# A decoder layer on one core: one written-out order for TensorE, with the scores and the values of two head pairs next to each other

### Which function is being tuned?

```python
def reference(x, ctx, ...):
    h = rmsnorm(layernorm(x)) * norm_scale
    q, k, v = (einsum('bsd,dhe->bshe', h, w) for w in (wq, wk, wv))       # 16 heads of 64
    weights = softmax(einsum('bqhd,bkhd->bhqk', q * 64 ** -0.5, k))
    x = x + einsum('bqhe,hed->bqd', einsum('bhqk,bkhd->bqhd', weights, v), w_out) + b_out
    qp, kp, vp = layernorm(x) @ Wq.T + bq, ctx @ Wk.T, ctx @ Wv.T + bv
    x = x + softmax(qp @ kp.T * 128 ** -0.5) @ vp @ Wo.T + bo
    f = relu(quant_linear(layernorm(x), w1, b1))                          # uint8 rows, int8 weights
    return x + quant_linear(f, w2, b2)                                    # the scales are maxima over all of x
```

### Which lines change?

All places, indices and bank roles of `step` go away. Each engine gets a function `first`, `mid` and `last` with its own written-out order and its own waits; seven PSUM banks are handed to products one by one; side tasks have semaphores of their own. The products are those of before. On TensorE the scores of two pairs stand behind each other in most places, and so do the values. A middle batch on TensorE, cut:

```diff
-            def step(kind, b, parity, i, j):
-                g = b * PAIRS + j
-                pe.wait_ge(prob_done, 2 * g + 1)
-                turn_probs(2 * j % 8, turned_in(kind, j, 0))
-                if ahead(kind, j, 4):
-                    project_qk((j + 4) % PAIRS, ..., q_banks[j % 2])
-                if task := side_at(kind, j, 0):
-                    side(kind, b, 1 - parity, i, task)
-                ...
-                    project_out((j - 2) % PAIRS)
-                turn_probs(2 * j % 8 + 1, turned_in(kind, j, 1))
-                ...
-                    values((j - 1) % PAIRS, (slot, slot + 1), 1 - parity if j == 0 else parity)
-                if task := side_at(kind, j, 1):
-                    side(kind, b, 1 - parity, i, task)
-                ...
-                    scores((j + 1) % 2)
-                if task := side_at(kind, j, 2):
-                    side(kind, b, 1 - parity, i, task)
+            def mid(b, p, i):
+                values(7, 1 - p, banks[2])
+                turn_context(1 - p, banks[6], ct_raw)
+                project_out(6)
+                turn_probs(0, banks[3])
+                turn_probs(1, banks[2])
+                project_out(7)
+                project_qk(4, p, banks[5])
+                turn_probs(2, banks[1])
+                turn_probs(3, banks[6])
+                project_values(3, p, banks[0])
+                project_values(2, p, banks[3])
+                pe.wait_ge(exp_done, b * H + 6)
+                pe.wait_ge(pT_done, b * H + 3)
+                scores(3, banks[4], banks[1])
+                pe.wait_ge(q_lo_done, b * PAIRS + 5)
+                scores(4, banks[6], banks[2])
+                pe.wait_ge(v_done[2], b + 1)
+                values(0, p, banks[0])
+                values(1, p, banks[5])
+                ...
+                scores(5, banks[6], banks[5])
+                ...
+                values(2, p, banks[0])
+                values(3, p, banks[2])
+                scores(6, banks[4], banks[6])
+                scores(7, banks[0], banks[1])
+                ...
+                values(4, p, banks[5])
+                values(5, p, banks[6])
+                scores(0, banks[0], banks[2])
+                scores(1, banks[5], banks[4])
+                ...
+                scores(2, banks[0], banks[4])
+                values(6, p, banks[5])
```

VectorE and ScalarE get matching orders. GpSimd, whose order was fixed by `step` (root, then scaling), gets one where a scaling may come ahead of a wait for a root's input; and VectorE no longer waits inside `statistics` and `normalise`:

```diff
-            def statistics(k, src, n):
+            def statistics(k, src):
                 for t in range(QT):
-                    last = nc.vector.bn_stats(stats[k][:, t, :], src[t])
-                last.then_inc(ln_stats[k], 1)
-                dve.wait_ge(ln_stats[k], n)
+                    done = nc.vector.bn_stats(stats[k][:, t, :], src[t])
+                done.then_inc(ln_stats[k], 1)
@@ GpSimd @@
-                if prepare and j == 1:
-                    inverse_root(0, b + 2)
-                if cross and j == 2:
-                    root_of_moments(1, b)
-                if more_scores:
-                    pool.wait_ge(rinv_done, 2 * g + 5)
-                    scale_probs((2 * j + 4) % 8)
+            def mid(b, p, i):
+                pool.wait_ge(rinv_done, b * H + 5)
+                scale_probs(4)
+                pool.wait_ge(ln_mv[1], b)
+                root_of_moments(1, b)
+                pool.wait_ge(rinv_done, b * H + 6)
+                scale_probs(5)
+                pool.wait_ge(ln_veps[0], b + 2)
+                inverse_root(0, b + 2)
+                scale_probs(6)
+                ...
```

More of the change, by code:

```diff
@@ L91, in decoder_layer @@
     LAST = B - 1
[L94 to L116, removed]
     def wait(eng, sem, value):
@@ L381, in ahead @@
[L381 to L399, removed]
+        x_rinv_done = sem("x_rinv_done")
@@ new lines, in decoder_layer @@
+        xw_raw = sem("xw_raw")
+        xw_hi_done = sem("xw_hi_done")
+        xw_free = sem("xw_free")
+        xe_raw = sem("xe_raw")
+        xe_free = sem("xe_free")
+        th_raw = sem("th_raw")
+        ht_hi_done = sem("ht_hi_done")
+        ht_lo_done = sem("ht_lo_done")
+        w_raw = [sem(f"w_raw{k}") for k in range(4)]
+        v_done = [sem(f"v_done{k}") for k in range(4)]
+        ct_raw = sem("ct_raw")
+        ct_hi_done = sem("ct_hi_done")
+        ct_lo_done = sem("ct_lo_done")
@@ new lines, in project_out, with project_values, turn_normed @@
+                done.then_inc(acc_raw, 1)
+            def project_values(quarter, vp, bank):
+                t, half = quarter // 2, quarter % 2
+                rows, cols = slice(t * P, (t + 1) * P), slice(half * 512, half * 512 + 512)
+                three_passes(bank[:], ht_hi[:, vp, rows], ht_lo[:, vp, rows], wv_hi[:, cols], wv_lo[:, cols]
+                             ).then_inc(w_raw[quarter], 1)
+            def turn_normed(normed, bank, done):
+                for t in range(QT):
+                    turned = nc.tensor.transpose(bank[:, t * P:(t + 1) * P], normed[:, t, :], ident[:])
+                turned.then_inc(done, 1)
@@ new lines, in turn_cross_probs, with weigh_context @@
+            def turn_cross_probs(t, bank):
+                for kt in range(CT):
+                    turned = nc.tensor.transpose(bank[:, kt * P:(kt + 1) * P], x_prob[:, t, kt * P:(kt + 1) * P], ident[:])
+                turned.then_inc(px_raw[t], 1)
+            def weigh_context(bank):
+                passes = ((c_rows_hi, x_pT_hi), (c_rows_lo, x_pT_hi), (c_rows_hi, x_pT_lo))
+                for kt in range(CT):
+                    for n, (rows, probs) in enumerate(passes):
+                        done = nc.tensor.matmul(bank[:, 0:S], rows[:, kt, :], probs[:, kt].rearrange("p t q -> p (t q)"),
+                                                start=(kt == 0 and n == 0), stop=(kt == CT - 1 and n == 2))
+                done.then_inc(u_raw, 1)
@@ L630, in keep_warm, with cross_out @@
+            def cross_out(bank):
+                for t in range(QT):
+                    done = nc.tensor.matmul(bank[:, t * D:(t + 1) * D], uT[:, t * P:(t + 1) * P], e_sb[:],
+                                            start=True, stop=True)
+                done.then_inc(ox_raw, 1)
             def keep_warm(count, lhs, rhs, dst):
@@ new lines, in last @@
+            def last():
+                pe.wait_ge(pT_done, 112)
+                values(7, 0, banks[6])
+                pe.wait_ge(q_lo_done, 60)
+                turn_probs(0, banks[3])
+                pe.wait_ge(o_done, 55)
+                project_out(6)
+                project_qk(4, 1, banks[5])
+                pe.wait_ge(o_done, 56)
+                project_out(7)
+                pe.wait_ge(exp_done, 117)
+                pe.wait_ge(load_c[0], 64)
+                turn_context(0, banks[0], ct_raw)
+                pe.wait_ge(prob_done, 114)
+                turn_probs(1, banks[1])
+                project_values(3, 1, banks[6])
+                pe.wait_ge(prob_done, 115)
+                pe.wait_ge(q_lo_done, 61)
+                turn_probs(2, banks[5])
+                pe.wait_ge(exp_done, 118)
+                scores(3, banks[4], banks[2])
+                pe.wait_ge(pT_done, 114)
+                pe.wait_ge(v_done[3], 8)
+                scores(4, banks[6], banks[1])
+                pe.wait_ge(ct_lo_done, 7)
+                pe.wait_ge(prob_done, 116)
+                turn_probs(3, banks[0])
+                project_values(2, 1, banks[3])
+                pe.wait_ge(pT_done, 115)
+                project_qk(5, 1, banks[5])
+                pe.wait_ge(pT_done, 116)
+                turn_normed(xn2, banks[0], xt_raw)
+                pe.wait_ge(exp_done, 119)
+                project_qk(6, 1, banks[4])
+                pe.wait_ge(v_done[2], 8)
+                values(0, 1, banks[3])
+                pe.wait_ge(q_lo_done, 62)
+                values(1, 1, banks[5])
+                pe.wait_ge(o_done, 57)
+                scores(5, banks[2], banks[3])
+                pe.wait_ge(prob_done, 117)
+                pe.wait_ge(xt_lo_done, 7)
+                turn_probs(4, banks[0])
+                pe.wait_ge(q_lo_done, 63)
+                project_values(1, 1, banks[4])
+                pe.wait_ge(exp_done, 121)
+                project_qk(7, 1, banks[6])
+                pe.wait_ge(o_done, 58)
+                pe.wait_ge(prob_done, 118)
+                turn_probs(5, banks[5])
+                project_out(0)
+                pe.wait_ge(pT_done, 117)
+                pe.wait_ge(prob_done, 119)
+                turn_probs(6, banks[0])
+                pe.wait_ge(prob_done, 120)
+                pe.wait_ge(v_done[1], 8)
+                turn_probs(7, banks[4])
+                pe.wait_ge(exp_done, 123)
+                cross_queries(banks[2])
+                project_out(1)
+                pe.wait_ge(pT_done, 118)
+                values(2, 1, banks[1])
+                pe.wait_ge(exp_done, 124)
+                scores(6, banks[3], banks[5])
+                pe.wait_ge(o_done, 59)
+                pe.wait_ge(q_lo_done, 64)
```

(337 more changed lines are left out.)

1350 lines of the change are left out of this document (894 added, 456 removed).

### What does the profiler show before the change?

One profiled execution on the slowest core, in us unless ns is written; L12 is line 12 of the kernel. 1 busy time (PEld: TensorE's weight loads), 2 busy tenths in 40 slices (PEclk: granted clock), 3 DMA queues, 4 the chain that ended last, 5 costly groups with the idle time before them and its releaser, 6 DMA issues.

```text
span 378.9 us, 9147 instructions
## 1 busy us (share of the span) xinstructions
PE 370.8 (98%) x3045; PEld 287.8 (76%) x3045; DVE 318.5 (84%) x769; ACT 258.1 (68%) x808; POOL 176.1 (46%) x202
## 2 busy tenths in 40 slices
PE   7999999999999999999999999999999999999996
PEld 7778877888778887788777887788787877776533
DVE  4898889879898889878988889878987988876895
ACT  4876667766777577766677667766776678735665
POOL 2665445555464545545564446635455435521000
PEclk9999999999999999999999999999999999999998
DMA  7500000001000100001000100000000100000003
GB/s 241 162 16 2 2 0 2 3 1 43 2 3 0 43 0 0 0 0 42 0 0 0 42 0 0 0 10 31 0 0 0 28 2 2 2 2 0 2 0 111
DMA packets 7190, 7.50 MB, mean 20 GB/s; under 512 B 1280, under 2 KB 5120, under 8 KB 7168
## 3 DMA queue, kind: packets, MB, share of 16 engines
q1 hardware_dynamic: 6736, 6.69, 5.7%
q10 hardware_dynamic: 432, 0.52, 0.5%
HBM read 6.16 MB, written 1.05 MB: 19 GB/s over the span
## 4 chain that ended last, share of the span: by engine, by line
PE 83%; DVE 7%; ACT 4%; issue 3%; DMA 1%; POOL 1%; ACTq 0%; POOLq 0%; DVEq 0%
PE o_bank L509 15%; PE turned_bank L500 14%; PE score L490 13%; PE acc_bank L516 7%; PE side_bank L459 4%; PE q_bank L459 3%; PE q_bank L461 3%; PE q_bank L460 3%; PE side_bank L460 3%; PE side_bank L461 3%; PE side_bank L570 3%; PE side_bank L632 2%; ACT prob L805 2%; DVE negmax L985 2%; PE side_bank L563 2%
## 5 line engine op out<-in xcount | busy, mean ns | idle before, releaser
L1377 POOL TENSOR_TENSOR prob<-prob,rinv 128x512 f32<-128x512 f32 x128 | 133.0, 1041 | 146.4 <-DVE rinv L989 146.4
L805 ACT ACTIVATE prob<-score,negmax 128x256 f32<-128x256 f32 x248 | 115.1, 474 | 37.1 <-DVE negmax L985 35.5
L992 DVE COPY pT<-turned_bank 128x512 f32<-128x512 f32 x124 | 84.2, 679 | 14.0 <-PE turned_bank L500 12.4
L985 DVE TENSOR_REDUCE negmax<-score 128x2 f32<-128x512 f32 x124 | 84.4, 681 | 2.7 <-PE score L490 0.7
L500 PE MATMUL turned_bank<-ident,prob 128*128 128x128 f32 x496 | 76.8, 277 | 0.3 <-DVE pT L992 0.2
L509 PE MATMUL o_bank<-pT,v_sb 128*64 128x256 f32 x504 | 68.3, 392 | 0.0
L500 PEld LDWEIGHTS turned_bank<-ident,prob 128*128 128x128 f32 x496 | 56.4, 141 | 8.4 <-POOL prob L1377 0.7
L805 ACT ACTIVATION_READ_ACCUMULATOR prob<-score,negmax 128x1 f32 x248 | 50.9, 205 | 0.0
L977 DVE TENSOR_TENSOR q_lo<-q_bank,q_hi 128x512 fp32r<-128x512 f32 x63 | 43.4, 688 | 8.3 <-ACT q_hi L796 6.7
L509 PEld LDWEIGHTS o_bank<-pT,v_sb 128*64 128x64 f32 x504 | 30.5, 136 | 19.7 <-issue 9.0
L490 PE MATMUL score<-q_hi 64*128 64x256 f32 x248 | 41.6, 330 | 0.2
(11 more groups left out here) (252 smaller groups left out, 665.1 us busy)
## 6 DMA issues: line engine op xcount, KB each, us to landing
c_sb<-in_ctx_dram SPq DMA_DIRECT2D x8, 256.0 KB, 2.7
x_sb<-in_x_dram SPq DMA_DIRECT2D x8, 128.0 KB, 2.4
out_dram<-xn_all SPq DMA_DIRECT2D x4, 256.0 KB, 2.2
big<-in_L_attn_wk_dram ACTq DMA_DIRECT2D x2, 256.0 KB, 4.7
big<-in_L_attn_wq_dram SPq DMA_DIRECT2D x2, 256.0 KB, 4.9
big<-in_L_attn_wv_dram SPq DMA_DIRECT2D x2, 256.0 KB, 5.9
wo_sb<-in_L_attn_w_out_dram SPq DMA_DIRECT2D x1, 512.0 KB, 6.9
w_sb<-in_L_ffn_w_dram SPq DMA_DIRECT2D x2, 256.0 KB, 4.4
```

The lines of the kernel that those rows point to most:

```text
L805: last = nc.scalar.activation(prob[:, slot, t, :], banks[r][:, t * S:(t + 1) * S], ACT.Exp, bias=negmax[:, slot, t:t + 1], scale=1.0, accu ...
L985: nc.vector.tensor_reduce(negmax[:, slot], banks[r][:].rearrange("p (t k) -> p t k", k=S), X_AXIS, ALU.max, negate=True).then_inc(max_done, 1)
L992: nc.vector.tensor_copy(pT[:, slot].rearrange("p k q -> p (k q)"), bank[:]).then_inc(pT_done, 1)
L1377: nc.gpsimd.tensor_tensor(prob[:, slot], prob[:, slot], rinv[:, slot].unsqueeze(2).to_broadcast([P, QT, S]), ALU.mult).then_inc(prob_done, 1)
```

### How long did it take before?

| | |
|---|---|
| median of 3 runs | 381.24 us |
| profiled execution, its own time | 380.68 us |
| its span | 378.9 us |
| granted TensorE clock, mean | 0.997 |
| PE busy | 370.8 us, 98% |
| DVE (VectorE) busy | 318.5 us, 84% |
| ACT (ScalarE) busy | 258.1 us, 68% |
| POOL (GpSimd) busy | 176.1 us, 46% |
| PE's share of the chain that ended last | 83% |
| projection of the first batch to the end of the attention | about 11 to 340 us |

### What was predicted before the run?

The prediction took TensorE to bound the attention: fewer shape changes save 15.6 us in six middle batches and 4 us in the first and last, 361.6 us at best; about 5 us return as waits, giving 367 us, between 359 and 376.

### Faster or slower?

The edit hardly moved the run time (+0.49%).

| | before | changed |
|---|---|---|
| median | 381.28 us (16 runs) | 383.25 us (16 runs) |
| ratio to before, 95% interval | | 1.0049 [1.0036, 1.0062] |
| profiled execution, its own time | 380.68 us | 382.25 us |
| its span | 378.9 us | 380.4 us |
| PE busy | 370.8 us, 98% | 354.7 us, 93% |

What follows compares the result with a forecast made beforehand.

Steps and rivals of the forecast that it cites:

- The freer GpSimd order alone is worth little.: GpSimd's freer order in the attention: by itself worth little, as GpSimd is busy only 22.69 of 43.00 us.
- each change between whole-array and half-array products costs TensorE about 0.2 us: Attention on TensorE: each switch between whole-array and half-array (64 rows or 64 columns) products costs about 0.2 us.
- the count falls from 27 to 14 in a middle batch: TensorE's shape changes in a middle batch: thirteen fewer at 0.2 us, 2.6 us a batch, 15.6 us in six.
- a batch lasts 39.8 us: Length of an attention batch, taken as (339.1 - 60.3) / 7 = 39.8 us.
- The sum: Saving on TensorE's path: 15.6 us in six middle batches plus 4 us, 19.6 us, with about 5 us given back.
- the argument on VectorE's load: VectorE in the attention: 34.7 us of work a batch, 93% of a 37.2 us batch, so some waits return.
- Some 4 us from the first and the last batch: First and last attention batches: each saves some ten shape changes on TensorE, 4 us together.
- About 5 us given back through waits in the new order: Attention: about a quarter of the saving returns as waits, from VectorE's load and banks that come free late.
- The strongest way to the other side: ScalarE or VectorE blocked in order: seven 0.4 us stalls a batch, ending near 384 us; chance of slower 0.07.

### Why was the prediction wrong?

Stated outright: the kernel got slower because GpSimd's scalings of the probabilities, let loose behind the three roots of a batch (the inverse square roots that GpSimd computes for VectorE's normalisations), ran at the same time as these normalisations and held them up, from 0.34 us each to as much as 1.08 us, 2.9 us in a batch; TensorE then waited for VectorE 2.55 us in a batch of 42.3 us. With GpSimd made to wait behind each root until the normalisation was done, and nothing else altered, the changed kernel took 369.6 us against 383.25 us. The kernel before, given one 1.04 us GpSimd multiplication at the same three places, showed long normalisations too (1.31 us for two in place of 0.60) and took 389.1 us against 381.4 us; how much of these 7.7 us is the hold-up, and how much is GpSimd's own later work, is not separated.

Step by step:

- "The freer GpSimd order alone is worth little." This is the step that failed. It was priced by GpSimd's busy share, about half, as if an engine with time to spare could do neither good nor harm. What it starts earlier was never laid beside what VectorE does at that moment; VectorE's new order, with the reciprocals ahead of the normalisation, had filled GpSimd's queue just then. It cost 13.6 us, more than the 11.8 us that the rest of the change saves.
- That each change between whole-array and half-array products costs TensorE about 0.2 us: right, if a little high. With GpSimd held, and scores and values of the middle batches taken apart again, seven more changes a batch, the kernel took 377.4 us against 369.6 us. In their profiles the six middle batches differ by 6.6 us, 0.16 us for each of 42 changes, and PE's busy time gives 0.18. The unaltered feed-forward part differs too, by 1.3 us, with a lower granted clock (0.96 against 0.99), so the 7.8 us are not all the price of the changes. By the Trainium skill, TensorEngine Tiling (Array Packing), Key Properties, changing the tiling mode, not just the tile, drains TensorE. The traces agree that the first costs time and the second does not. In the changed kernel the first pass of the scores ends 0.32 us after a whole-array pass, and the ones behind it end 0.11 or 0.12 us apart, though each row holds two heads, one in each half of the array:

```profile
226.04 0.40 PE L410 MATMUL bank<-wv_hi,ht_lo 128*128 128x512 f32 x1
226.37 0.39 PE L438 MATMUL bank<-q_hi 64*128 64x256 f32 x2
226.59 0.28 PE L438 MATMUL bank<-q_lo,q_hi 64*128 64x256 f32 x2
226.71 0.28 PE L438 MATMUL bank<-q_hi,q_lo 64*128 64x256 f32 x2
226.83 0.28 PE L438 MATMUL bank<-q_hi 64*128 64x256 f32 x2
```

- That the count falls from 27 to 14 in a middle batch: right. PE's busy time in a middle batch fell by 2.0 us, 0.15 us for each of the thirteen that are gone; thirteen times 0.2, as forecast, would be 2.6.
- That a batch lasts 39.8 us: wrong. The forecast divided the time from the first residual to the last by seven, and the last of these stretches is only 29.0 us long in the kernel before. A middle batch lasts 41.7 us. The sum was not touched by it, since the length stands only in the argument on VectorE's load.
- Some 4 us from the first and the last batch: too high; all that lies outside the six middle batches is 2.4 us shorter in the changed kernel.
- About 5 us given back through waits in the new order: with the hold-up gone, a middle batch is 1.7 us shorter where thirteen changes at 0.18 us are 2.3, so about 4 us are given back in the six batches. In the changed kernel as it stood TensorE waited 2.55 us in each, some 15 us. 369.6 us is near the 367 us forecast: the terms of the sum hold roughly, but for the one that it put at nothing.
- The strongest way to the other side named engines blocked in order behind one late product. The loss did come through VectorE, but from an instruction that ran longer, not from one that waited for a product.

By the Trainium skill, SBUF — State Buffer, Who interferes with whom, VectorE in its two-port mode, which `tensor_scalar` can enter, and GpSimd share a pair of SBUF ports as a lock: whoever starts first holds it for its instruction and the other is blocked, while `tensor_reduce` never contends. The traces agree: a normalisation ends just behind the scaling that was running (0.09 us behind, at the batch's end), and a reduction over the same rows took 0.40 us beside a scaling. That it is this port pair and no other shared part, no run here shows; the experiments show only that the overlap in time is the cause.

Holding GpSimd at the root of the batch's last normalisation alone gave 8.4 of the 13.6 us, 374.7 us: there TensorE's next work waited behind that normalisation, and 1.37 us less on VectorE was 1.37 us less in the batch. Holding GpSimd at the other two as well took another 1.30 us off VectorE and 0.88 us off the batch.

### What carries over to other kernels?

When an order is loosened so that GpSimd can run ahead, look at what VectorE does at those moments, not at GpSimd's busy share: an order that looks like a needless wait may be what keeps the two apart. In a trace such a hold-up is no idle time; it shows as the same instruction at the same shape with a wide spread between its least and its longest time. When an engine that should gain goes idle, follow its waits to the engine behind and compare that engine's durations, line by line, before blaming the order. And take the length of a repeated stage from one repetition, not from a mean that has the last one in it.

### What did the runs show of the hardware?

- A change of shape on TensorE (128 rows and columns, 64 rows, 64 columns, in any order) costs about 0.15 to 0.18 us: thirteen fewer in a batch took 2.0 us off TensorE's busy time, and seven more put 1.29 us on it and 1.1 us on the batch. The profile has it as busy time, so that "98% busy" hid between 4 and 5 us in every batch of 41.7 us (an estimate, 27 times these figures).
- Two normalisations of 0.30 us take 1.96 us beside three queued GpSimd scalings: on average 1.02 us each, so each is held. Beside a single GpSimd instruction of 1.04 us the two take 1.31 us, and only one is held. The scalings themselves stay at 1.04 us.
- Beside such a scaling these kept their times: a reduction out of SBUF (0.40 us), batch statistics out of SBUF (0.49 us for two), copies out of PSUM (0.69 us; none of the 128 of the changed kernel takes more than 0.694 us, with GpSimd busy 46% of the time).
